# Products of unused result on TensorE, and the rows of x loaded by ScalarE's queue, in a mixing and routing stage

**Profile.** One profiled execution on the slowest core, in us unless ns is written; L12 is line 12 of the kernel. 1 busy time (PEld: TensorE's weight loads), 2 busy tenths in 40 slices (PEclk: granted clock), 3 DMA queues, 4 the chain that ended last, 5 costly groups with the idle time before them and its releaser, 6 DMA issues. The chain is left out here.

```text
span 2201.1 us, 46042 instructions
## 1 busy us (share of the span) xinstructions
PE 1942.8 (88%) x12102; PEld 1652.7 (75%) x12102; DVE 1657.7 (75%) x4281; ACT 1119.7 (51%) x2433; POOL 1120.4 (51%) x1150
## 2 busy tenths in 40 slices
PE   5739999999999999999897888189999999999996
PEld 4537777777777777777675666089999999999996
DVE  4758898999999999999884665256666666666665
ACT  4534454544545444454433444156666666666664
POOL 3557777777777777777750255412222222222222
PEclk8968999999999999999996555589999999999998
DMA  6686666666666666666553565577777677777775
GB/s 198 202 285 171 168 173 163 173 174 169 173 169 169 170 175 171 170 169 172 161 141 101 160 201 181 154 194 191 188 191 187 185 191 187 191 190 189 191 187 145
DMA packets 259479, 391.82 MB, mean 178 GB/s; under 512 B 48936, under 2 KB 197440, under 8 KB 259288
## 3 DMA queue, kind: packets, MB, share of 16 engines
q1 hardware_dynamic: 191016, 234.79, 34.6%
q0 software_dynamic: 61984, 149.58, 29.6%
q10 hardware_dynamic: 6416, 6.76, 0.9%
HBM read 319.62 MB, written 73.02 MB: 178 GB/s over the span
## 5 line engine op out<-in xcount | busy, mean ns | idle before, releaser
L406 POOL DMA_INDIRECT edge_G<-node_table,edge_idx x784 | 754.5, 962 | 245.2 <-issue 232.6
L1753 POOL DMA_INDIRECT out_x<-ffn_y,ffn_tags x108 | 199.4, 1847 | 582.6 <-ACT ffn_y L1863 555.6
L1000 PE MATMUL edge_O<-edge_G,edge_oh 128*128 128x264 f32 x1568 | 389.8, 402 | 1.5 <-DVE edge_G L631 1.5
L1000 PEld LDWEIGHTS edge_O<-edge_G,edge_oh 128*128 128x128 f32 x1568 | 296.2, 195 | 50.9 <-DVE edge_G L631 1.6
L1766 DVE TENSOR_TENSOR ffn_w_low<-ffn_w_whole,ffn_w_high 128x1368 fp32r<-128x1368 f32 x165 | 265.6, 1636 | 26.5 <-ACT ffn_w_high L1849 26.5
L1849 ACT ACTIVATE ffn_w_high<-ffn_w_whole 128x1368 fp32r<-128x1368 f32 x165 | 228.4, 1384 | 7.1 <-DMA ffn_w_whole<-in_w2T 4.9
L631 DVE TENSOR_TENSOR edge_G<-edge_G,edge_W 128x1792 f32<-128x1792 f32 x112 | 225.3, 2012 | 0.2 <-ACT edge_W L810 0.2
L969 PEld LDWEIGHTS edge_RB<-edge_erw,edge_oht 128*128 128x128 f32 x1582 | 200.0, 200 | 12.1 <-issue 6.9
L969 PE MATMUL edge_RB<-edge_erw,edge_oht 128*128 128x32 f32 x1582 | 195.8, 278 | 4.9 <-DMA edge_erw<-right_scores 4.9
L1881 ACT ACTIVATE ffn_h_high<-ffn_h 114x512 fp32r<-114x512 f32 x162 | 102.4, 632 | 191.2 <-DVE ffn_h L1795 191.2
L1798 DVE TENSOR_TENSOR ffn_h_low<-ffn_h,ffn_h_high 114x512 fp32r<-114x512 f32 x162 | 112.1, 692 | 113.2 <-ACT ffn_h_high L1881 113.2
(11 more groups left out here) (317 smaller groups left out, 5589.3 us busy)
## 6 DMA issues: line engine op xcount, KB each, us to landing
ffn_w_whole<-in_w1T SPq DMA_DIRECT2D x56, 684.0 KB, 4.9
ffn_w_whole<-in_w3T SPq DMA_DIRECT2D x56, 684.0 KB, 6.3
ffn_w_whole<-in_w2T SPq DMA_DIRECT2D x56, 684.0 KB
edge_dstb<-in_dst_cols SPq DMA_DIRECT2D x115, 196.0 KB, 3.8
aggregate<-edge_osum SPq DMA_DIRECT2D x112, 132.0 KB
ffn_xr<-rows_by_expert SPq DMA_DIRECT2D x56, 258.0 KB, 2.8
edge_G<-node_table,edge_idx POOLq DMA_INDIRECT x784
node_table<-edge_G POOLq DMA_DIRECT2D x50, 144.0 KB, 2.3
```

Source lines behind the costliest of these rows:

```text
L406: pool.indirect_dma_start(G[:, b, t, :], None, table, bass.IndirectOffsetOnAxis(idx[:, half, b, t:t + 1], 0)).then_inc(gathered[b], 16)
L1000: pe.matmul(pO[c][:, 0:AGG], oh[:, c, t, :], G[:, b, t, 0:AGG], start=(t == 0), stop=(t == ET - 1))
L1753: pool.indirect_dma_start(out, bass.IndirectOffsetOnAxis(tags[:, b, tt, 0:1].bitcast(I32), 0), y[:, b, tt, :], None, bounds_check=NODES - ...
```

**Old kernel.**

| what | value |
|---|---|
| median of three runs | 2210.27 us |
| the profiled execution's own time, and its span | 2202.85 us, 2201.1 us |
| mean granted TensorE clock over the span | 0.909 |
| busy: PE, PEld, DVE, ACT, POOL | 88%, 75%, 75%, 51%, 51% |
| first instruction of the mixing and routing stage | 1168.58 us |
| last scatter issued; first load of the experts' rows | 1409.46 us; 1423.32 us |

**Reference program.**

```python
xn = _layernorm(x, axis=-1)                       # x: 6250 x 256
x = x + graph_attention(xn, ...) + linear_attention(xn[None], ...)[0]
# feed forward, on _layernorm(x)
logits = flat @ router_w.T                        # 8 experts
probs = softmax(logits); topk_probs, topk_idx = top_k(probs, 2)
topk_probs = topk_probs / (sum(topk_probs) + 1e-09)
gates = einsum('nk,nke->ne', topk_probs, onehot(topk_idx))
h = silu(einsum('nc,ehc->neh', flat, w1)) * einsum('nc,ehc->neh', flat, w3)
x = x + einsum('ne,nec->nc', gates, einsum('neh,ech->nec', h, w2))
```

**Modification.** Four products of 128x512 zeros run on TensorE at the stage's start, before its first wait. One product of the identity and the first half of the mixing matrix (128x256) runs in every tile after the transposes, and five products of zeros run before the wait for each batch's choice. All write the bank `p_total`, and nothing reads them: the bank's own product, after the last batch, starts anew. The load of a tile's rows of x goes from SyncE's queue to ScalarE's: tiles 0 and 1 at the start, then tile t + 2 after the deviation of tile t.

```diff
@@ sync, load(t)
                 sp.dma_start(xT[:, b, :], xnT_d[t:t + 1, :, :].rearrange("o p n -> (o p) n")).then_inc(tile_in[b], 16)
-                sp.dma_start(xb[:, b, :], x[t * P:t * P + P, :]).then_inc(tile_in[b], 16)
@@ scalar
+            def load_nodes(t):
+                if t >= B:
+                    act.wait_ge(xa_ok, t - B + 1)
+                act.dma_start(xb[:, t % B, :], x[t * P:t * P + P, :]).then_inc(tile_in[t % B], 16)
+
...
+            load_nodes(0)
+            load_nodes(1)
             for t in range(NT):
                 deviation(t)
+                if t + 2 < NT:
+                    load_nodes(t + 2)
                 if t >= 1:
@@ tensor
+            def idle_products(n):
+                for _ in range(n):
+                    pe.matmul(p_total[:, :], zeros[:, 0:P], zeros[:, :], start=True, stop=True)
+
+            idle_products(4)
             pe.wait_ge(rw_in, 16)
             pe.wait_ge(counted, CONSTANTS)
             attention_part(0)
...
                 turn_nodes(t)
                 if t == NT - 1:
                     expert_logits(t)
+                pe.matmul(p_total[:, 0:DIM], ident[:, :], mix[:, 0, :], start=True, stop=True)
                 k = batch_due(t)
                 if k is not None:
                     w = BATCHES[k][1] - BATCHES[k][0]
+                    idle_products(5)
                     pe.wait_ge(chosen_ok, k + 1)
```

More of the change, by code:

```diff
@@ L1300, in feed_forward, with combine_and_route @@
         turns_i = outer.enter_context(nc.sbuf_tensor("turns", [1, 2], I32))
-        combine_and_route(nc, x, xnT_d, agg_d, mix, bias_parts, ones_33, router, ident, eps_col, sent_d, tab, turns_i, out)
+        combine_and_route(nc, x, xnT_d, agg_d, mix, bias_parts, ones_33, router, ident, eps_col, zeros, sent_d, tab, turns_i, out)
         experts(nc, sent_d, tab, turns_i, w1T, w3T, w2T, ident, zeros, out)
-def combine_and_route(nc, x, xnT_d, agg_d, mix, bias_parts, ones_33, router, ident, eps_col, sent_d, tab, turns_i, out):
+def combine_and_route(nc, x, xnT_d, agg_d, mix, bias_parts, ones_33, router, ident, eps_col, zeros, sent_d, tab, turns_i, out):
     E, B = EXPERTS, 3
```

**Effect.** The kernel needs nearly the same time, 0.36% more.

The changed kernel took 2216.11 us, the median of 20 runs (2207.79 to 2226.29), against 2208.43 us before in 20 runs: a ratio of 1.0036, 95% interval 1.0023 to 1.0049. It is a little slower, where 2172 us and a range of 2150 to 2204 us had been forecast. The profiled execution spans 2215.5 us. In it the mixing and routing stage takes 262.8 us from its first instruction (1172.68 us) to the first load of the experts' rows (1435.48 us), where it took 254.7 us: 8.1 us more, about the 7.7 us between the medians, so the change in time lies in this stage.

A forecast was written before the change was run, and what follows sets the result against it. TensorE at half clock was taken to bound the mixing and routing stage. The first batch 14 us earlier and some 20 us less waiting by GpSimd gave about 34 us: from 2203 to 2210 us down to 2172, range 2150 to 2204.

The forecast's parts named there:

- the term for this load: Mixing and routing stage: the load of x lands after 2.9 us, giving 2.85 us per tile; fifty tiles save 42 us.
- That the clock would rise early: Mixing and routing stage: the added products raise TensorE's granted clock early from 0.50, 1.2 GHz.
- That it would stay up: Mixing and routing stage: once risen, TensorE's clock was expected to stay up.
- That TensorE would then need about 2.35 us per tile: Mixing tiles at full clock: 3.69 / 2 plus 0.5 us for the added product, 2.35 us of TensorE per tile.
- That the products at the start and in the batches' waits cost nothing: Stage start and batches' waits: these products run where TensorE waits anyway.
- That the load of x would be the next limit, at 2.85 us per tile: Mixing tiles: x's load, issued after the deviation of two tiles before, lands after 2.9 us; estimated 2.85 us per tile.
- That the batches cost what they did: Batches in the stage: the forecast sum held no added cost there; some 12 us appeared only if the clock stayed half.
- That GpSimd's scatters set the end: Stage's end: 100 scatters in about 128 us after first routing; first batch 14 us earlier, some 20 of 32 us waits go.
- The strongest way to the other side: Mixing stage: clock stays at half, products cost 48 us plus some 12 at batches, 2265 us; slower by over 1%: 0.11.

**Why the prediction was wrong.**

The main cause: the rows of x are asked for too late, so that waits for them take what the faster TensorE gives. With the products alone, and x loaded by SyncE three tiles ahead, the kernel took 2170.19 us (2209.41 before); with the load moved as well it took 2216.11 us. The move costs about 46 us beside a fast TensorE, and about 10 us beside a slow one (2219.69 us with the move alone). With the load left on ScalarE's queue and only issued one tile earlier the kernel took 2175.16 us.

The step of the prediction that failed is the term for this load. It put one landing time on all 50 tiles, 2.85 us each, and nothing on the batches. Measured, the tiles before the first batch came every 2.88 us, those beside the first batch's scatters (22 to 31) every 3.38 us, and the three gaps at the batches grew by 17.1 us, so that the tiles took 6.2 us more in all instead of 42 us less.

- **That the clock would rise early: right.** The granted clock is 1.00, 2.4 GHz, from 1180 to 1229 us, where it had been 0.50. That it would stay up was wrong: it falls at each batch, and is 0.66 on average from 1229 to 1264 us. With the products alone it falls there too (0.66 from 1230 to 1250 us), so the late load is not needed for that.
- **That TensorE would then need about 2.35 us per tile: right.** With the products alone the tiles at full clock come every 2.42 to 2.53 us.
- **That the products at the start and in the batches' waits cost nothing: not quite.** The four at the start took 6.40 us and the first mixing product came 6.3 us after the stage's first instruction in place of 4.4 us; the first tile's sum came 0.7 us later. Those at a batch outlast the wait that they were to fill, as shown below.
- **That the load of x would be the next limit, at 2.85 us per tile: right in kind, and right in size for the tiles before the first batch alone**, where the mean is 2.88 us (49.0 us for 17 tiles). There is some luck in that size: the prediction does not say how a landing time of 2.9 us becomes a time per tile, and the loop measured is 2.17 us from the issue to the first use and 0.75 us from there to the next issue. The load is issued by a chain that itself waits for the load before, so every delay of a transfer delays the tile by as much. Once the scatters run, from 1264 to 1290 us, a load is awaited for 2.27 to 3.76 us, 2.79 us on average, and the tiles from 22 to 31 come every 3.38 us at a granted clock of 1.00, not much better than the 3.69 us at half clock.
- **That the batches cost what they did: wrong, and not in the sum at all.** At each batch the write of finished tiles to the output is issued just ahead of the load that the next tile needs, and that load is then awaited for about 6 us. In the kernel before SyncE had issued the loads ahead of the write. No run moved the write itself; that it holds the load up is read from the order of the two issues and from the waits. The gap at a batch runs from VectorE's sum of one tile to that of the next, with the routing between them. The three gaps grow by 5.0, 5.9 and 6.2 us, 17.1 us in all; VectorE's waits for x in them, 4.1, 5.1 and 4.8 us, are most of it. That is more than the 10.6 us that the tiles before the first batch save. In the stretches between the batches, nothing is saved or lost but 1 us or so. All in all the tiles take 205.7 us in place of 199.5.
- **That GpSimd's scatters set the end: right.** They start on a batch when it is routed. The first batch was to come 14 us earlier: counted from the stage's first instruction, the first scatter came 4.9 us earlier (75.9 us in place of 80.8). Of the 32.4 us of waits for later batches 20 were to go: they became 46.2 us, so the stage ended later although its first batch came earlier. With the products alone the first scatter came 17.3 us earlier and 19.8 us of the waits went. That this kernel's 2170.19 us lies so near the forecast of 2172 us is chance: no load limits its tiles.
- **The strongest way to the other side, a clock that stays at half, was not the one that came.** The clock rose; the loop through the load took the gain back.

The stretches at the first batch show how the late load stops TensorE, and where the clock falls (busy us and count for PE, PEld, DVE, ACT and POOL, then clock, DMA share, GB/s; the kernel after):

```profile
1222.00:1230.00 8.00, 7.27 (x37) 5.31 (x36) 5.86 (x26) 5.12 (x15) 0.00 (x0) 1.00 0.66 195
1230.00:1234.00 4.00, 1.08 (x7) 0.64 (x6) 0.15 (x2) 0.03 (x1) 0.00 (x0) 0.86 1.06 353
1234.00:1238.00 4.00, 4.00 (x12) 2.95 (x13) 2.06 (x10) 3.27 (x7) 0.00 (x0) 0.50 0.68 199
1238.00:1242.00 4.00, 4.00 (x7) 1.75 (x7) 3.52 (x13) 1.32 (x2) 0.00 (x0) 0.50 0.16 46
1242.00:1246.00 4.00, 4.00 (x14) 2.24 (x13) 2.64 (x11) 0.00 (x0) 0.00 (x0) 0.86 0.00 0
```

While the write runs at 353 GB/s, TensorE is busy for 1.08 of 4 us. The clock then falls to 0.50, and the five products of zeros run mostly at half speed, 6.70 us. With the products alone the same five took 4.46 us, still at full clock, and were done 2.16 us before the ranking could start; there the clock fell only behind this wait (0.73 from 1230 to 1232 us, then 0.50). In the kernel after they finish only after the choice they stand ahead of is made:

```profile
1238.58 6.70 PE L1668 MATMUL comb_count<-zeros 128*128 128x512 f32 x10
...
1243.30 0.44 DVE L1500 TENSOR_TENSOR_SCAN comb_so_far<-comb_resets,comb_taken 128x136 f32<-128x136 f32 x1
...
1245.76 0.29 DVE L1509 TENSOR_TENSOR comb_index<-comb_rank,comb_region 128x128 f32<-128x128 f32 x1 [1.12 <-PE comb_rank L1689]
```

The choice is there at 1243.74 us, the product that ranks it starts behind the last product of zeros, and VectorE waits 1.12 us for it where it had waited 0.42 us. That is 0.7 us at this batch, and 4.7 us in place of 1.4 over all four, small beside the wait for x: without these five products the kernel took 2213.47 us.

The Trainium skill ("DMA: Bandwidth & Descriptors", section "Issuing engines are not separate DMA queues") says that transfers started by different engines run on the same 16 DMA engines and interleave, and that a second issuing engine saves only the time of the issue. The trace agrees: a load on ScalarE's queue behind a write on SyncE's was awaited for 6.32 us in place of 2.17. The Trainium skill ("TensorE: Matmul & The Clock Gate", section "HAM oscillation — how this bites in real kernels") describes a clock that falls while TensorE waits for a transfer, again and again. This trace agrees: a wait of 3.61 us for x, and then products of 2.08 us that had taken 1.03. Here it comes only at the batches.

**What to carry to other kernels.**

Products of unused result can buy a stage its clock: alone they made this kernel 1.75% faster. But a faster engine shortens the time in which the next loads must land, so look at what event issues each load, and count the lead in time from that event, not in tiles; a load whose issue waits, through any engine's program order, for the load before it is one turn ahead whatever its index says. And look at what else is put on the DMA engines just before it: here a write of the output issued ahead of a load that was needed next stopped TensorE for up to 3.61 us.

**What the runs showed of the hardware.**

Products of 128x512 zeros did raise the clock: in the changed kernel it was 0.50 from 1238 to 1242 us and 0.86 on average from 1242 to 1246 us, with little but them, and at the very end the ranking, on TensorE. The one product per tile was enough to raise it too: without the five products at the batches the clock was 0.50 from 1254 to 1258 us, behind the first batch, and 1.00 from 1262 to 1290 us; with the load moved and none of the products it averaged 0.54 from 1256 to 1296 us, though TensorE was busy for 37.98 of those 40 us. A load of 128 KB that is awaited for 2.17 us before the scatters, with the DMA engines busy about half the time (0.49), was awaited for 6.32 us behind a write of the output, on another engine's queue. And the tiles under the scatters, which seemed bound by the load's traffic in the change, ran at 2.42 to 2.53 us with the same traffic once the load was issued early: with the products alone the core moved 249 GB/s between 1250 and 1290 us, against 208 GB/s in the change.
